# The last slots of a software-pipelined attention kernel: another order of work on TensorE, GpSimd and VectorE

### What does this kernel compute?

```python
xn = layer_norm(x, norm_g, norm_b)                      # per token
q = softmax((xn @ Wq + bq) by head, over the features)
k = softmax((xn @ Wk + bk), over the tokens)
v = xn @ Wv + bv
ctx = einsum('bnhd,bnhl->bhdl', k, v)
y = einsum('bnhd,bhdl->bnhl', q, ctx).reshape(B, T, D)
scale, shift = split(silu(cond) @ emb_W + emb_b)        # per sequence
h = silu(layer_norm(y, sn_g, sn_b) * (1 + scale) + shift) @ out_W + out_b
return x + cond * h
```

### What was edited?

TensorE's list from slot 128 on was: y 126, out 125, ctx 127, turned y 126, y 127, out 126, turned y 127, out 127. It becomes: y 126, ctx 127, out 125, y 127, turned y 126, turned y 127, out 126, out 127. The blank matmuls are placed anew: 13, 8, 8 and 19 before out 125, y 127, out 126 and out 127; now 20, 12 and 7 before ctx 127, turned y 127 and out 127. On GpSimd the gate and the residual of sequence 125 move from the head of slot 129 to slot 128, behind c_lo of 127 and ahead of s_lo of 126; those of the last sequence go to VectorE, right behind its o1. Slots up to 127 keep their order.

```diff
--- before.py
+++ after.py
@@ -422,6 +422,27 @@
                 three(ps[:, :, :], [(xt[:, c, :], xt[:, KC + c, :], w_hi[key][:, c, :], w_lo[key][:, c, :])
                                     for c in range(KC)]).then_inc(done, 1)
 
+            def out_project(b):
+
+                pe.wait_ge(sl_rdy, b + 1)
+                if b >= 1:
+                    pe.wait_ge(o1_rdy, b)
+                else:
+                    pe.wait_ge(osplit_rdy, KC)
+                three(ps_o[:, :, :], [(s_hi[:, b % 2, c, :], s_lo[:, b % 2, c, :], w_hi["o"][:, c, :], w_lo["o"][:, c, :])
+                                      for c in range(KC)]).then_inc(o_ps, 1)
+
+            def turn_y(b):
+
+                pe.wait_ge(yhat_rdy, b + 1)
+                if b >= 1:
+                    pe.wait_ge(s_rdy, b)
+                else:
+                    pe.wait_ge(gam_rdy, 1)
+                for d in range(KC):
+                    mm = pe.transpose(ps_yT[:, d, :], yhat[:, b % 2, d * P:(d + 1) * P], ident[:, :])
+                mm.then_inc(yT_ps, 1)
+
             def one(n):
                 for b in once(n + 8):
                     turn_vectors()
@@ -430,8 +451,6 @@
                 for b in each(n):
                     token_proj(b, "v", ps_v, v32_rdy, v_ps)
                 for b in each(n - 2):
-                    if b == B - 1:
-                        fill_tail(8)
                     pe.wait_ge(qT_in[b % 2], 16 * (b // 2 + 1))
                     pe.wait_ge(cl_rdy, b + 1)
                     pe.wait_ge(ctx_rdy, made["ctx"])
@@ -439,6 +458,9 @@
                     for d in range(KC):
                         mm = three(ps_cy[:, d, :], [(qT[:, b % 2, d, :], qT[:, b % 2, KC + d, :], c_hi[:, b % 2, d, :], c_lo[:, b % 2, d, :])])
                     mm.then_inc(y_ps, 1)
+                for b in each(n - 3):
+                    if b == B - 2:
+                        turn_y(b)
                 for b in once(n + 7):
                     k_bias()
                 for b in once(n + 3):
@@ -471,20 +493,11 @@
                 for b in once(n - 2):
                     spread_max("bnd", ps_o, P)
                 for b in each(n - 3):
-                    if b == B - 3:
-                        fill_tail(13)
-                    if b == B - 2:
-                        fill_tail(8)
+                    if b < B - 3:
+                        out_project(b)
+                for b in each(n - 1):
                     if b == B - 1:
-                        fill_tail(19)
-                    pe.wait_ge(sl_rdy, b + 1)
-                    if b >= 1:
-                        pe.wait_ge(o1_rdy, b)
-                    else:
-                        pe.wait_ge(osplit_rdy, KC)
-                    three(ps_o[:, :, :], [(s_hi[:, b % 2, c, :], s_lo[:, b % 2, c, :], w_hi["o"][:, c, :], w_lo["o"][:, c, :])
-                                          for c in range(KC)]).then_inc(o_ps, 1)
-                for b in each(n - 1):
+                        fill_tail(20)
                     pe.wait_ge(kT_in[b % 2], 16 * (b // 2 + 1))
                     pe.wait_ge(vl_rdy, b + 1)
                     if made["y"]:
@@ -494,6 +507,9 @@
                         f = slice(d * P, (d + 1) * P)
                         mm = three(ps_cy[:, d, :], [(kT[:, b % 2, d, :], kT[:, b % 2, KC + d, :], v_hi[:, b % NV, f], v_lo[:, b % NV, f])])
                     mm.then_inc(ctx_ps, 1)
+                for b in each(n - 3):
+                    if b == B - 3:
+                        out_project(b)
                 for b in each(n):
                     if b >= 1:
                         pe.wait_ge(qsum_rdy, b)
@@ -505,14 +521,15 @@
                 for b in once(n + 3):
                     turn_cond()
                 for b in each(n - 2):
-                    pe.wait_ge(yhat_rdy, b + 1)
-                    if b >= 1:
-                        pe.wait_ge(s_rdy, b)
-                    else:
-                        pe.wait_ge(gam_rdy, 1)
-                    for d in range(KC):
-                        mm = pe.transpose(ps_yT[:, d, :], yhat[:, b % 2, d * P:(d + 1) * P], ident[:, :])
-                    mm.then_inc(yT_ps, 1)
+                    if b == B - 1:
+                        fill_tail(12)
+                    if b != B - 2:
+                        turn_y(b)
+                for b in each(n - 3):
+                    if b == B - 1:
+                        fill_tail(7)
+                    if b > B - 3:
+                        out_project(b)
 
             slots(one)
 
@@ -872,6 +889,15 @@
                         dve.wait_ge(o2_rdy, b - 1)
                     stt(o1[:, b % 2, :], ps_o[:, :, :].rearrange("p c d -> p (c d)"), tabs[:, b, T_OUT:T_OUT + 1],
                         bias["o"][:, :], ALU.mult, ALU.add).then_inc(o1_rdy, 1)
+                    if b == B - 1:
+                        dve.wait_ge(o1_rdy, B)
+                        dve.wait_ge(gate_in[b % 4], 16 * (b // 4 + 1))
+                        dve.wait_ge(o3_rdy, b)
+                        tt(o2[:, b % 2, :], o1[:, b % 2, :], gate[:, b % 4, :], ALU.mult).then_inc(o2_rdy, 1)
+                        dve.wait_ge(o2_rdy, B)
+                        dve.wait_ge(xres_in[b % 4], 16 * (b // 4 + 1))
+                        dve.wait_ge(out_done[b % 2], 16 * (b // 2))
+                        tt(ot[:, b % 2, :], o2[:, b % 2, :], xres[:, b % 4, :], ALU.add).then_inc(o3_rdy, 1)
                 for b in once(n + 1):
                     cond_silu()
                 for b in once(n - 1):
@@ -1003,21 +1029,31 @@
                 pool.wait_ge(ohi_rdy, c + 1)
                 tt(w_lo["o"][:, c, :], w32["o"][:, c, :], w_hi["o"][:, c, :], ALU.subtract).then_inc(osplit_rdy, 1)
 
+            def gate_out(b):
+
+                pool.wait_ge(o1_rdy, b + 1)
+                pool.wait_ge(gate_in[b % 4], 16 * (b // 4 + 1))
+                if b >= 2:
+                    pool.wait_ge(o3_rdy, b - 1)
+                tt(o2[:, b % 2, :], o1[:, b % 2, :], gate[:, b % 4, :], ALU.mult).then_inc(o2_rdy, 1)
+
+            def add_x(b):
+
+                pool.wait_ge(o2_rdy, b + 1)
+                pool.wait_ge(xres_in[b % 4], 16 * (b // 4 + 1))
+                if b >= 2:
+                    pool.wait_ge(out_done[b % 2], 16 * (b // 2))
+                tt(ot[:, b % 2, :], o2[:, b % 2, :], xres[:, b % 4, :], ALU.add).then_inc(o3_rdy, 1)
+
             def one(n):
                 for b in once(n - 2):
                     tables()
                 for b in each(n - 4):
-                    pool.wait_ge(o1_rdy, b + 1)
-                    pool.wait_ge(gate_in[b % 4], 16 * (b // 4 + 1))
-                    if b >= 2:
-                        pool.wait_ge(o3_rdy, b - 1)
-                    tt(o2[:, b % 2, :], o1[:, b % 2, :], gate[:, b % 4, :], ALU.mult).then_inc(o2_rdy, 1)
+                    if b < B - 3 or b == B - 2:
+                        gate_out(b)
                 for b in each(n - 4):
-                    pool.wait_ge(o2_rdy, b + 1)
-                    pool.wait_ge(xres_in[b % 4], 16 * (b // 4 + 1))
-                    if b >= 2:
-                        pool.wait_ge(out_done[b % 2], 16 * (b // 2))
-                    tt(ot[:, b % 2, :], o2[:, b % 2, :], xres[:, b % 4, :], ALU.add).then_inc(o3_rdy, 1)
+                    if b < B - 3 or b == B - 2:
+                        add_x(b)
                 for b in each(n + 3):
                     pool.wait_ge(xve_rdy, b + 1)
                     if b >= 2:
@@ -1028,6 +1064,10 @@
                 for b in each(n - 1):
                     pool.wait_ge(ch_rdy, b + 1)
                     tt(c_lo[:, b % 2, :, :], ctx32[:, b % 2, :, :], c_hi[:, b % 2, :, :], ALU.subtract).then_inc(cl_rdy, 1)
+                for b in each(n - 1):
+                    if b == B - 1:
+                        gate_out(B - 3)
+                        add_x(B - 3)
                 for b in once(n - 1):
                     split_out(2)
                 for b in once(n - 1):
```

### Where does the old version spend its time?

One profiled execution on the slowest core, in us unless ns is written; L12 is line 12 of the kernel. 1 busy time (PEld: TensorE's weight loads), 2 busy tenths in 40 slices (PEclk: granted clock), 3 DMA queues, 4 the chain that ended last, 5 costly groups with the idle time before them and its releaser, 6 DMA issues.

```text
span 1633.3 us, 42187 instructions
## 1 busy us (share of the span) xinstructions
PE 1614.1 (99%) x14554; PEld 1051.9 (64%) x14554; DVE 1311.4 (80%) x3147; ACT 1201.6 (74%) x2853; POOL 1166.0 (71%) x1171
## 2 busy tenths in 40 slices
PE   8999999999999999999999999999999999999997
PEld 4666666666666666666666666666666666666664
DVE  5887887887887887888888888888888888888874
ACT  4777777777777777777777777777777777777764
POOL 0577777777777777777777777777777777777776
PEclk8999999999999999999999999999999999999999
DMA  7567767677667676677777676677677676677663
GB/s 232 91 143 157 148 149 158 147 149 159 146 149 160 146 151 158 146 152 161 141 153 160 142 153 162 140 153 161 141 154 159 143 154 160 140 158 156 137 134 94
DMA packets 482716, 245.01 MB, mean 150 GB/s; under 512 B 413868, under 2 KB 413896, under 8 KB 482504
## 3 DMA queue, kind: packets, MB, share of 16 engines
q1 hardware_dynamic: 482448, 242.30, 68.6%
q10 hardware_dynamic: 56, 0.01, 0.0%
HBM read 108.02 MB, written 33.55 MB: 87 GB/s over the span
## 4 chain that ended last, share of the span: by engine, by line
PE 96%; DVE 1%; issue 1%; POOL 1%; DMA 1%; ACT 0%; POOLq 0%; DVEq 0%
PE ps_k L320 21%; PE ps_v L320 20%; PE ps_q L320 20%; PE ps_o L320 20%; PE ps_cy L320 10%; PE ps_yT L514 3%; DMA xT<-x 1%; PE ps_v L396 1%; POOL w_o L1014 0%; PE ps_cy L345 0%; PE ps_o L401 0%; POOL w_q L1020 0%; PE ps_yT L354 0%; PE ps_o L368 0%; POOL s_lo L1044 0%
## 5 line engine op out<-in xcount | busy, mean ns | idle before, releaser
L320 PE MATMUL ps_k<-xT,w_hi_k 128*128 128x128 f16 x4096 | 356.8, 219 | 0.1
L320 PE MATMUL ps_k<-xT,w_lo_k 128*128 128x128 f16 x2048 | 349.6, 219 | 0.0
L320 PE MATMUL ps_v<-w_hi_v,xT 128*128 128x512 f16 x1024 | 325.4, 379 | 2.5 <-DMA xT<-x 2.5
L320 PE MATMUL ps_q<-w_hi_q,xT 128*128 128x512 f16 x1024 | 325.4, 379 | 1.6 <-DVE q L841 1.6
L320 PEld LDWEIGHTS ps_k<-xT,w_hi_k 128*128 128x128 f16 x4096 | 314.8, 98 | 0.7 <-issue 0.2
L645 ACT ACTIVATE ps_yT<-ps_yT,tabs 128x128 f32<-128x128 f32 x512 | 189.4, 430 | 170.8 <-PE ps_yT L514 170.6
L613 ACT ACTIVATE ps_k<-ps_k,knb,qk_fac 128x128 f32<-128x128 f32 x512 | 218.9, 428 | 111.6 <-DVE knb L831 111.5
L1044 POOL TENSOR_TENSOR s_lo<-w_q,s_hi 128x512 f16<-128x512 f32 x128 | 148.9, 1163 | 194.1 <-ACT s_hi L662 194.1
L923 DVE SCALAR_TENSOR_TENSOR w_q<-w_v,ps_yT 128x512 f32<-128x512 f32 x128 | 88.1, 688 | 154.3 <-ACT w_v L654 154.3
L320 PEld LDWEIGHTS ps_k<-xT,w_lo_k 128*128 128x128 f16 x2048 | 200.4, 98 | 0.0
L320 PE MATMUL ps_o<-w_hi_o,s_hi 128*128 128x512 f16 x512 | 194.1, 379 | 2.5 <-POOL s_lo L1044 2.5
(11 more groups left out here) (165 smaller groups left out, 3946.4 us busy)
## 6 DMA issues: line engine op xcount, KB each, us to landing
xin<-in_x_dram SPq DMA_DIRECT2D x128, 256.0 KB, 3.0
xres<-in_x_dram SPq DMA_DIRECT2D x128, 256.0 KB, 3.0
embw<-in_cond_dram SPq DMA_DIRECT2D x128, 256.0 KB, 4.1
out_dram<-w_q SPq DMA_DIRECT2D x128, 256.0 KB, 2.4
embw<-in_L_cond_emb_W_dram SPq DMA_DIRECT2D x1, 2048.0 KB, 15.5
xT<-x SPq DMA_TRANSPOSE x128, 4.6
kT<-k SPq DMA_TRANSPOSE x128, 3.1
qT<-q SPq DMA_TRANSPOSE x128, 3.1
```

The lines of the kernel that those rows point to most:

```text
L320: mm = pe.matmul(out_ap, lhsT, rhs, start=(at == 0), stop=(at == total - 1))
```

### What were the times without the change?

| what | value |
|---|---|
| median of 3 runs | 1633.79 us (1633.18 to 1635.98) |
| the profiled execution: time, span | 1635.07 us, 1633.3 us |
| busy share of the span: TensorE, VectorE, ScalarE, GpSimd | 99%, 80%, 74%, 71% |
| TensorE busy from 1602 to 1610, from 1620 to 1625, from 1625 to 1630 | 6.82 of 8 us, 4.19 of 5 us, 2.28 of 5 us |
| GpSimd at the start of the end: output of 124 (o2, ot), then c_lo of 127 | 1609.35, 1610.69, then 1611.92 for 1.16 us |
| last output (127): o1, o2, ot | VectorE 1627.32 for 0.75 us, GpSimd 1628.15 for 1.26 us, GpSimd 1629.49 for 1.26 us |
| granted TensorE clock at the end, after the last matmul ended at 1627.28 | 1.00 up to 1631.0, 0.86 from 1631.0 to 1631.5, 0.50 after that |

### What happened to the run time?

The edit hardly moved the run time (+0.23%).

The changed kernel takes 1639.2 us (median of 14 runs, 1636.88 to 1643.11). Beside it the kernel before was run anew: 1635.45 us (14 runs, 1633.18 to 1638.51). The ratio is 1.0023, with a 95% interval of 1.0016 to 1.0031: about 3.75 us slower. The profiled execution of the changed kernel took 1639.15 us, with a span of 1637.4 us.

A forecast was written before the change was run, and what follows sets the result against it. TensorE was taken as full up to slot 127, and the last sequences' chain as the limit after 1602 us. Delays of 2.95 us less 1.2 us back gave +1.75, 1635.5 us; the forecast was 1635.8 us, range 1634.4 to 1638.8.

The forecast's parts named there:

- the sum: Last sequences: 2.95 us of delay against 1.2 us back, +1.75 us, giving 1635.5 us.
- the way the delay arises: After 1602 us: turned y of 126 moves behind y of 127, so s32 of 126 delays y32 of 127 on VectorE.
- a fall of TensorE's clock: After 4 us of idle TensorE, out 126 and perhaps part of out 127 at half speed: 1.5 to 4 us more.
- level: Time of the kernel before to which the sum was added: 1633.79 us, the median of three runs.
- turned y of 127 1.9 us late: TensorE: turned y of 127 at 1620.95 instead of 1619.01, as y32 of 127 starts at 1617.3 instead of 1614.37.
- The earlier ctx: ctx of 127 some 0.9 us earlier brings nothing: c_lo waits for GpSimd until 1611.92, y of 127 stays at 1613.18.
- o1 of 126 ahead of s32 of 127: VectorE: s32 of 127 waits behind o1 of 126 and starts at 1624.85, another 1.0 us late.
- The last output on VectorE: Last gate and residual: two operations of about 0.7 us for two of 1.26 and their hand-over, 1.2 us back.
- The order alone: Last sequences without any clock fall: 1.9 and 1.0 us late, 1.2 us back, +1.75 us in sum.
- the case without it: Clock fall left out of the sum, 1635.5 us; within 0.2% was given 0.66, slower by over 0.2% 0.32.
- the 4.1 us that the prediction read: End of the trace before: the clock fell to half 4.1 us after the last matmul, beside 4 us of idle predicted.

### Why was the prediction right or wrong?

The prediction was 1635.8 us, within 1634.4 to 1638.8, and most likely no difference beyond 0.2%; measured were 1639.2 us and a ratio of 1.0023. The direction of the sum and the way the delay arises were right; the size was not, and 1639.2 us lies outside the range. Two terms missed: the sum put a fall of TensorE's clock at nothing, which cost 1.7 us, and it started from a level 1.6 us too low. With either one set right the forecast of 1635.8 would have been 1637.4 or 1637.5 us and the measured time still some 1.7 us away; with both it is 1639.1.

Times called a tail run from the start of the turned y of sequence 125 to the end of the span, one profiled execution each.

**The main cause.** The loss comes from one place: the turned y of sequence 126 now stands behind y of 127 on TensorE. With it alone put back ahead of y of 127 the kernel took 1635.58 us, beside 1635.38 for the kernel before and 1639.2 for the changed one, and the tail became 4.3 us shorter than in the changed kernel (31.2 for 35.5 us; the kernel before has 32.0, as the other moves together gain 0.8 us). It acts through VectorE's order, which the change left alone: s32 of 126 (the end of its activation) comes ahead of y32 of 127 (y taken out of PSUM and scaled) there, so the first step of the last sequence's normalisation waits for the whole activation of the sequence before it. y32 of 127 began 4.14 us after y of 127 in the changed kernel and 1.53 us with that turned y early. The prediction had this: turned y of 127 1.9 us late, measured 1.95 (19.66 for 17.71 us after the turned y of 125). That is a net figure: with the turned y of 126 early, that of 127 came at 17.12, since the out projection of 126 no longer stands ahead of it, so the misplaced step cost 2.5 us there. The Trainium skill says in "PSUM — Partial Sum Buffer", section "Engine vs sequencer instructions", that the queues of ScalarE, VectorE and GpSimd are strictly first in, first out. The trace agrees: y of 127 was complete by 1614.6, and its reader y32 started 3.3 us later, at 1617.91, right behind s32 of 126, ahead of which VectorE idled 4.37 us.

**The earlier ctx gains nothing.** The prediction said that ctx of 127 comes 0.9 us earlier and that c_lo of 127 (GpSimd's part of ctx, which y of 127 needs) still starts no earlier, since the output of 124 holds GpSimd. VectorE's ctx32 of 127 started 8.16 us after the turned y of 125 instead of 8.99, c_lo at 10.60 instead of 10.62. The output of 125, moved ahead of s_lo of 126, costs nothing by the trace of the changed kernel: it ends at 1616.23, and s_hi of 126, for which s_lo waits, at 1618.66. It was not moved back alone.

**o1 of 126 ahead of s32 of 127.** On VectorE the end of 127's activation (s32) waits behind o1 of 126, the step that reads the out projection of 126 (out 126). The prediction put this at 1.0 us. With 27 blank matmuls to keep the clock up in both, and the two steps turned round, s32 of 127 began 2.93 us after its turned y instead of 3.95, and the tail was 1.0 us shorter (32.8 for 33.8).

**The last output on VectorE.** The gate and the residual of sequence 127 on VectorE were predicted to give back 1.2 us. With them put back on GpSimd, the tail was 1.2 us longer (36.7 for 35.5), and the kernel took 1639.98 us; that median alone, beside 1639.2, would not show it.

**The order alone.** The prediction's terms, 1.9 us for the turned y of 127, 1.0 for o1 of 126 and 1.2 back, made +1.75 us. (By its own figures out 127 is 2.98 us late and not 2.95, which changes nothing.) With 27 blank matmuls instead of 12 ahead of the turned y of 127 the order is the same and the clock stays full, and the tail is 33.8 us for 32.0: +1.8 us.

**Where it failed: the sum put the clock at nothing.** The prediction saw 4 us of idle TensorE ahead of the turned y of 127, saw the clock fall 4.1 us after the last matmul of the trace before, priced it at 1.5 to 4 us, and still took the case without it as the likeliest, with about one chance in three for slower by over 0.2%. In the changed kernel the engine idled 3.93 us, the granted clock was at 0.50 (1.2 GHz) from 1622 to 1625, and o1 of 126 started 4.97 us after the turned y of 127.

With enough blank matmuls (27 for 12, idle 0.70 us) the clock stayed at 1.00 (2.4 GHz), this stretch took 3.28 us, and the tail ended 1.7 us earlier. The size was in the range priced, near its lower end, as the clock was back at 1.00 before out 126 was through: seven of its twelve matmuls ran slow. What failed is the choice to leave the term out of the forecast. Order and clock together make the 3.5 us by which the tail grew: 1.8 of order and 1.7 of clock. The turned y of 126 behind y of 127 is behind both, since it makes the gap too: with it early the gap is 1.83 us and the clock holds. By the trace, the slow out 126 reaches the end through o1 of 126: th of 127, the last input of s32, was complete at 1624.86, and s32 stood until 1627.20 behind that o1. That s32 put ahead of it would have saved the clock's share too was not run. The Trainium skill, "TensorE: Matmul & The Clock Gate", section "What's actually happening", says that a clock gate sets one of two rates by how busy the engine has been of late. The trace agrees: after 3.93 us without a matmul the clock went to 0.50, and a matmul took 0.63 us at 0.50 and 0.38 us at 1.00.

**A second miss: the level.** The sum was added to 1633.79 us, the median of three runs. More runs of the same kernel gave 1635.45 (14) and 1635.38 (33), 1.6 us higher. That is nearly half of the effect of 3.75 us. On the right level the forecast would have read about 1637.4 us, and 1639 with the clock.

### What carries over to other kernels?

An instruction moved earlier on one engine gains only if every in-order queue behind it lets its followers through: check what stands ahead of the reader on the next engine. Here the reader (y32 of 127) stood behind a step whose input the move had made late. And an idle gap on TensorE costs twice when it is long enough for the clock to fall: fill it, or keep in it the real work that was there, and count such a gap as a cost in the likeliest case when the same trace shows the clock fall after one as long. Here the clock fell with gaps of 3.93 and 3.94 us and held with gaps of up to 1.83 us; what lies between was not tried. Where a change acts on 30 of 1600 us, compare tails from a common instruction, as executions differ by more than the effect, and take the level from many runs: the median of three was 1.6 us off.

### What was not expected of the hardware?

- The clock can fall after work has resumed. In the changed kernel TensorE idled from about 1617.6 to 1621.57, and the clock was still 1.00 up to 1621.5 and 0.68 on average from 1621.5 to 1622. With the last output on GpSimd it idled 3.94 us, and the turned y and the first matmul of out 126 (0.38 us) still ran at full rate before the matmuls went to 0.63 us.
- The fall does not come at a fixed distance from the last matmul. At the end of the six traces, where no matmul follows, the granted clock fell 4.1 us after it in the kernel before, 2.7 in the changed one, 4.1 with the turned y of 126 early, 2.5 with s32 of 127 first, 3.4 with the last output on GpSimd, and not within 4.5 us with 27 blank matmuls alone. So the 4.1 us that the prediction read is one draw, and a gap of 3.9 us need not meet the fall in every execution. Each kernel has one trace; the mean granted clock of the runs was 0.994 for the changed kernel and for the last output on GpSimd, and 0.996 to 0.997 for the other kernels, which fits a fall in most executions and does not prove it.
- The scatter between runs of one kernel, 1632.83 to 1639.63 us in 33 runs, is larger than the effect of 3.75 us, and what of it the profiles show is made ahead of the tail. The turned y of 125 started at 1599.43 in the run with 27 blank matmuls and at 1605.31 in that with the turned y of 126 early. Between these two, the granted clock from 10 to 20 us was 0.95 and 0.73, and from 40 to 60 us 1.00 and 0.91:

```profile
10.00:20.00 10.00, 8.68 (x46) 5.88 (x47) 4.83 (x13) 4.12 (x5) 0.00 (x0) 0.95 1.04 401
```

```profile
10.00:20.00 10.00, 9.46 (x39) 6.47 (x39) 3.35 (x4) 4.01 (x4) 0.00 (x0) 0.73 1.05 402
```

  The first is a row of the run with 27 blank matmuls, the second of that with the turned y of 126 early. From 100 to 1590 us the clock was 1.00 in both. Over the 33 runs of the kernel before, a longer time went with a lower mean granted clock (correlation -0.82). That the early clock makes the whole scatter was not tried.
